# Copies innermost in the stack transfers, and gate rows from finished modulation columns, in a two-layer diffusion-transformer kernel

## The diff under test

Two things are changed. In `stack_traffic` the two access patterns of a stack transfer put the three copies inside the 24 rows of parts instead of around them, and the four heads of a group become one contiguous run; the 72 stack rows hold the same values in another order, the same order for QS and KS. In `gate_rows` a gate vector comes from one matmul of the finished modulation column (bias already added), spread over 128 columns, with the identity; before, it took one matmul of the condition with the weight block and one that added the bias. For that, the modulation columns of layer 1 are made in step 1 of the loop, and the gate rows in steps 0, 2 and 3.

```diff
@@ rooms_in_turns
-                if t < 3:
-                    use("M0", "gates", t)
-                if t == 3:
+                if t == 1:
                     use("M0", "mods", 1)
+                elif t < 4:
+                    use("M0", "gates", max(t - 1, 0))
@@ stack_traffic
-                sp.dma_start(QS[b][0:ROWS, G * g:G * (g + 1), :],
-                             bass.AP(rows.tensor, rows.offset, [[0, 3]] + [list(a) for a in rows.ap])
+                sp.dma_start(QS[b][0:ROWS, G * g:G * (g + 1), :].rearrange("r h t -> r (h t)"),
+                             bass.AP(rows.tensor, rows.offset, [[H * N, 3 * D], [0, 3], [1, w]])
                              ).then_inc(s_stack[b][g], 16)
                 rows = scr_k[b].rearrange("p d n -> (p d) n")[0:3 * D, g * w:(g + 1) * w]
-                one = [list(a) for a in rows.ap]
-                sp.dma_start(KS[b][0:ROWS, G * g:G * (g + 1), :],
-                             bass.AP(rows.tensor, rows.offset, [[D * H * N, 3]] + one)).then_inc(s_stack[b][g], 16)
+                sp.dma_start(KS[b][0:ROWS, G * g:G * (g + 1), :].rearrange("r h t -> r (h t)"),
+                             bass.AP(rows.tensor, rows.offset, [[H * N, 3 * D], [D * H * N, 3], [1, w]])
+                             ).then_inc(s_stack[b][g], 16)
@@ gate_rows
-                    pe.wait_ge(s_w[f"wmod{gl}"], 16)
-                    r = VECS["L0_b_mod" if gl == 0 else "L1_b_ada"] + gi
-                    dst = ps[:, (k % 4) * C:(k % 4 + 1) * C]
-                    pe.matmul(dst, silu_c[:, b:b + 1].broadcast_to([P, P]),
-                              W[f"wmod{gl}"][:, gi * C:(gi + 1) * C], start=True, stop=False)
-                    last = pe.matmul(dst, ident[0:NV, r:r + 1].broadcast_to([NV, P]), vecs[:, :],
-                                     start=False, stop=True)
+                    pe.wait_ge(s_mod, gl + 1)
+                    last = pe.matmul(ps[:, (k % 4) * C:(k % 4 + 1) * C],
+                                     mod[gl][:, gi, b:b + 1].broadcast_to([P, P]), ident[:, :], start=True, stop=True)
@@ TensorE, the loop of layer 0
-                        if t < 3:
-                            gate_rows(t)
-                        if t == 3:
+                        if t == 1:
                             mod_columns(1)
+                        elif t < 4:
+                            gate_rows(max(t - 1, 0))
```

## The computation

```python
# layer 0: x as (2, 512, 128), 16 heads of 8; the condition c gives shifts, scales and gates
c_proj = silu(c) @ W_mod + b_mod                      # 6 vectors of 128 per batch
shift_a, scale_a, gate_a, shift_m, scale_m, gate_m = split(c_proj, 6)
x_norm = ln(x) * (1 + scale_a) + shift_a
q, k, v = split(x_norm @ W_qkv + b_qkv, 3)            # full attention over 512 rows
attn = softmax(q @ k.T * scale) @ v                   # per head
x = x + gate_a * (attn @ W_proj + b_proj)
x = x + cross_attention(ln(x), context)               # 77 keys
x = x + gate_m * mlp(ln(x) * (1 + scale_m) + shift_m)
# layer 1: windows of 64 rows, top-16 cross attention, SwiGLU
m = silu(c) @ w_ada + b_ada                           # 9 vectors of 128, three of them gates
...
```

## Baseline

| quantity | value |
|---|---|
| median of 3 runs | 507.16 us (504.2 to 510.65) |
| the profiled execution's own time | 507.0 us |
| its span | 505.3 us |
| TensorE matmul busy | 383.8 us (76%) |
| VectorE busy | 303.5 us (60%) |
| ScalarE busy | 204.4 us (40%) |
| GpSimd busy | 109.4 us (22%) |
| mean granted TensorE clock | 0.814 of full speed |
| chain that ended last, by engine | PE 53%, DVE 24%, issue 10%, ACT 7%, DMA 3% |
| HBM read, written | 8.69 MB, 2.62 MB |

### Its profile

How to read it: one execution, slowest core, us unless ns; L and a number is a source line. 1 busy time by engine, 2 the same in 40 slices (tenths; PEclk the granted TensorE clock), 3 DMA queues, 4 the chain that set the end, 5 groups by cost and what they waited for, 6 DMA issues and landing times.

```text
span 505.3 us, 9017 instructions
## 1 busy us (share of the span) xinstructions
PE 383.8 (76%) x3346; PEld 227.0 (45%) x3346; DVE 303.5 (60%) x1279; ACT 204.4 (40%) x304; POOL 109.4 (22%) x128
## 2 busy tenths in 40 slices
PE   1957990079999899888997969897747657773976
PEld 1744540023223332566765554776335434452554
DVE  4362371059999881556655364323598999998232
ACT  1230000036666568355673313232244545553511
POOL 7044500070000010210012140001044344444010
PEclk9976555559999999989999978556687777877889
DMA  7121311400000000000000000000000000000000
GB/s 213 32 96 79 147 58 79 141 22 2 3 2 2 0 2 1 1 1 2 2 1 0 1 5 3 7 3 3 1 1 3 0 1 2 1 2 0 2 21 22
DMA packets 10667, 12.16 MB, mean 24 GB/s; under 512 B 2234, under 2 KB 8959, under 8 KB 10623
## 3 DMA queue, kind: packets, MB, share of 16 engines
q1 hardware_dynamic: 10325, 11.55, 6.9%
q0 software_dynamic: 256, 0.01, 0.0%
q10 hardware_dynamic: 42, 0.01, 0.0%
HBM read 8.69 MB, written 2.62 MB: 22 GB/s over the span
## 4 chain that ended last, share of the span: by engine, by line
PE 53%; DVE 24%; issue 10%; ACT 7%; DMA 3%; POOL 1%; SPq 1%; ACTq 0%; DVEq 0%
PE psum L1332 7%; PE psum L1392 5%; PE psum L1360 4%; PE psum L1345 4%; DVE left L1158 3%; DVE left L1165 3%; PE psum L1229 3%; PE psum L1491 3%; DVE mx L1103 2%; PE psum L1375 2%; DVE top L1155 2%; PE psum L1403 2%; DVE top L1162 2%; PE psum L1459 2%; PE psum L1415 2%
## 5 line engine op out<-in xcount | busy, mean ns | idle before, releaser
L1103 DVE TENSOR_REDUCE mx<-psum 128x1 f32<-128x512 f32 x128 | 80.3, 681 | 49.1 <-PE psum L1332 49.0
L717 ACT ACTIVATE big<-psum 128x1024 f32<-128x1024 f32 x64 | 62.3, 1022 | 71.4 <-PE psum L1345 71.1
L1345 PE MATMUL psum<-QS,KS 75*128 75x512 bf16 x128 | 39.4, 395 | 27.1 <-issue 26.7
L1332 PE MATMUL psum<-KS,QS 72*128 72x512 bf16 x128 | 52.4, 448 | 6.3 <-DMA KS<-scr_k 3.1
L547 POOL TENSOR_TENSOR rstd<-vareps,minus_half 128x4 f32<-128x4 f32 x12 | 12.2, 1020 | 197.6 <-DVE vareps L887 197.5
L1392 PE MATMUL psum<-kblk,qf 128*128 128x308 f32 x128 | 47.3, 502 | 1.1 <-DVE qf L1036 0.8
L1403 PE MATMUL psum<-ident,pr 128*77 128x128 f32 x256 | 39.5, 305 | 9.9 <-POOL pr L658 9.8
L1403 PEld LDWEIGHTS psum<-ident,pr 128*77 128x77 f32 x256 | 35.3, 170 | 18.0 <-POOL pr L658 13.3
L658 POOL TENSOR_TENSOR pr<-pr,early 128x616 f32<-128x616 f32 x16 | 23.9, 1492 | 56.1 <-ACT early L827 38.9
L1360 PE MATMUL psum<-big,V 128*9 128x512 f32 x256 | 34.3, 609 | 0.5 <-ACT big L717 0.5
L1332 PEld LDWEIGHTS psum<-KS,QS 72*128 72x128 bf16 x128 | 11.6, 103 | 49.7 <-DVE mx L1103 23.5
(11 more groups left out here) (193 smaller groups left out, 695.3 us busy)
## 6 DMA issues: line engine op xcount, KB each, us to landing
QS<-scr_q SPq DMA_DIRECT2D x8, 288.0 KB
KS<-scr_k SPq DMA_DIRECT2D x8, 288.0 KB
scr_q<-qp SPq DMA_DIRECT2D x2, 384.0 KB, 7.8
scr_k<-kp SPq DMA_DIRECT2D x2, 384.0 KB, 6.1
early<-in_L_xcond_w_ada_dram SPq DMA_DIRECT2D x1, 576.0 KB, 7.8
wmlp<-in_L_xcond_W_mlp_dram SPq DMA_DIRECT2D x2, 256.0 KB, 3.6
scr_k<-kp SPq DMA_DIRECT2D x2, 256.0 KB, 7.8
wm<-in_L_xcond_w_m_dram SPq DMA_DIRECT2D x1, 512.0 KB, 12.3
```

Source lines behind the costliest of these rows:

```text
L717: freed(act.activation(pT[:, u % 2, 1024 * half:1024 * (half + 1)], ps, ACT.Exp), "sT", 0, u, half)
L1103: freed(dve.tensor_reduce(mx[:, n % 3, NT * hh + q:NT * hh + q + 1], ps, AX_X, ALU.max), "max", t, q)
L1332: filled(pe.matmul(ps, QS[b][0:ROWS, h, q * P:(q + 1) * P], KS[b][0:ROWS, h, :], start=True, stop=True), "max", j, q)
L1345: last = pe.matmul(ps[:, t * N:(t + 1) * N], KS[b][0:ROWS + 3, h, kt * P:(kt + 1) * P], QS[b][0:ROWS + 3, h, :], start=True, stop=True)
```

## Measured

Faster: a run takes 7.2% less time than it did.

| quantity | before | after |
|---|---|---|
| median | 506.87 us (504.2 to 510.65) | 470.56 us (468.22 to 472.91) |
| the profiled execution's own time | 507.0 us | 472.4 us |
| its span | 505.3 us | 470.6 us |
| mean granted TensorE clock | 0.814 | 0.833 |

The ratio is 0.9279 with a 95% interval of 0.9195 to 0.9362: 36 us less. The medians are of four runs each, among them the three of before shown above.

What follows compares the result with a forecast made beforehand. The prediction took a transfer, not arithmetic, to bound the kernel around the change: first transposed scores at 103.65 - 3 - 7 + 1 - 26.7, 68 us, about 36 us earlier, plus 2 us for the clock, gave 469 us, range 460 to 478.

Steps and rivals of the forecast that it cites:

- The main cause of the gain: Stack transfers: 3 of 16 DMA engines at 79 GB/s before, work expected on about 12 after the change.
- The size of the speed-up: Stack transfers: one of 288 KB falls from 3.7 us to roughly 1 to 1.5 us.
- First failed term: TensorE's idle time before the first transposed scores: all 26.7 us go, as these wait only for their own maxima.
- Second failed term: TensorE's work before the wait: 3 us saved on the first stack, 7 on gate rows, about 1 given back.
- 3 us for the first stack: First stack's 9.87 us transfer shrinks until TensorE's earlier work, to about 40.7 us, limits it: 3 us saved.
- 7 us for the gate rows: Gate matmuls on the same chain: twenty of 0.72 us become ten, 7 us saved.
- less 1 us: The wait for the second layer's columns, moved up, gives back about 1 us.
- the first transposed scores at 68 us: Start of the first transposed scores: 103.65 - 3 - 7 + 1 - 26.7 gives 68 us, about 36 us earlier.
- the pipeline behind did shift as a whole: Everything behind the first transposed scores: a steady pipeline paced by TensorE and VectorE that shifts as a whole.
- The 2 us added for a higher clock: With idle stretches gone the granted clock may rise earlier, worth 0 to 6 us; 2 us of it taken.
- The rival, half the clock deep into the pipeline: Clock stays 0.50 into the earlier pipeline; seventeen steps, some 2.2 us more each, give about 512 us; slower: chance 0.01.

## Review

### Why the prediction was right, and where two of its terms were not

The prediction was 469 us in a range of 460 to 478; measured were 470.56. The main cause of the gain is the one it named: the transfers that bring the stacked rows ran on 3 of the 16 DMA engines and held back the small maximum rows issued after them, and they now run on up to 12. But the sum came out by luck: one term was too favourable, another too small, and they cancelled.

**The bound was a transfer queue.** Before, TensorE had the first maxima at 76.95 us and then stood still for 26.7 us; the maximum rows it needed were issued at 85.42 us, behind stack issues held up for 3.5 to 5 us each, and then queued on the DMA engines as well: one of them took 13.9 us from issue to landing, against a median of 1.7 for all such transfers. So 8.5 us of the wait lie ahead of the issue and 18.2 us behind its start. With the new gate rows but the old transfers TensorE was ready 12.4 us earlier, the wait grew from 26.7 to 38.6 us, and the kernel took 507.86 us, a ratio of 0.9993 (0.9962 to 1.0024) to the kernel before. With the new transfers but the old gate rows it took 476.63 us, a ratio of 0.937 (0.9317 to 0.9424). So the transfers are worth some 32 us by themselves (508.59 less 476.63), the gate rows nothing by themselves.

**It is the number of engines, not the place of the copies.** The old transfers showed a DMA share of 0.19 (3 of 16) and 79 GB/s. With each transfer split into three, one for each copy, rows in the old order but 24 rows outermost, the rate was 163 to 175 GB/s and the kernel took 474.2 us (one run). With the copies innermost but 21 rows outermost the share was 0.44 (7 of 16), the rate 161 GB/s, and the kernel took 480.69 us (one run), part of it for twice as many issues. The packets of the first three maximum rows, 48 of 256 bytes, show the same split (each of the three transfers is 16 packets). Before, 39 of them moved by 91.0 us and 9 only from 102.0 us on, as 13 free engines and 3 busy ones would have it; after the change 12 moved by 59.2 us and 36 from 63.2 us on, which fits 4 free and 12 busy. The Trainium skill (DMA: Bandwidth & Descriptors, "Why a DMA increments its semaphore by 16 and not by 1") says that the engines number the largest k of at most 16 that divides the slowest dimension of both access patterns; by it 3 and 72 rows give 3, 21 and 63 give 7, and 24 and 72 give 12. This case's shares agree for 3 and 7, and 0.76 to 0.77 in the run with one transfer for each copy (24 and 24 rows) agrees with 12.

**The size of the speed-up was a little high.** The prediction took 1 to 1.5 us for a 288 KB transfer in place of 3.7. At the 178 GB/s of the changed kernel (53 to 57 us) it is 1.66 us (294,912 bytes): up to four times the engines gave 2.3 times the rate.

**First failed term: the wait does not vanish.** The prediction subtracted all 26.7 us, as if the rows would be there when their maxima are through. Measured, 7.33 us stayed: the maximum rows are issued at 56.5 us and still queue behind batch 1's stack transfers, issued from 50.1 us on, so that they land 7.9 to 8.1 us after their issue. With the first group's rows issued ahead of that batch's transfers they landed in 1.7 us and the wait was gone, which shows what it was.

**Second failed term: the work ahead of the wait shrank by more.** The prediction gave 3 us for the first stack, 7 us for the gate rows, less 1 us. Measured, TensorE was through the first maxima at 58.74 us and not at 76.95, 18.2 us earlier. 4.5 us of it are the first stack (scores from 39.40 us, not 43.87): its transfer took 5.75 us and not 9.87. The step that failed is that twenty gate matmuls of 0.72 us become ten at the same cost. At a clock of 0.50 an old one took 0.72 us, while ten new ones in the run with the old transfers took 1.71 + 1.71 + 0.85 = 4.27 us, 0.43 each. From the start of the gate matmuls to the start of what follows them, over the three steps, it is 14.0 us before (45.44 to 51.07, 52.87 to 58.50 and 60.30 to 63.03) and 3.0 us in the changed kernel, partly at the full clock: 11 saved, not 7. Another 1.8 us are the modulation columns of layer 1, the same eighteen matmuls in 1.9 us instead of 3.7 where the clock stood at 1.00 and not at 0.50 (from 43.2 us after, from 64.8 us before).

**The two cancel, by luck.** The prediction had the first transposed scores at 68 us; they start at 66.07, because a wait that was 7.3 us too short in the sum met work that was 9.2 us too long in it. From there on the mechanism held: the last projection of layer 0's cross attention still comes 37.8 us earlier, so the pipeline behind did shift as a whole, as predicted. The 2 us added for a higher clock came in another place than expected. Ahead of the wait the clock was 1.00 from 38 to 45 us, 0.71 to 50 us and 0.92 to 53 us, where it had been 0.50 to 0.52 from 43.8 us on; the 1.8 us of the modulation columns and 1.3 us of the gate rows (4.27 less 3.0) give an estimate of 3 us, which is inside the 18.2 us. Behind the wait nothing was gained: 3 us of the lead went again between layer 0's cross attention and the end of layer 1, in stretches whose granted clock was lower than before the change (0.69 against 0.74 over the longest).

**The parts do not add.** The gate rows are worth 0 with the slow transfers and about 4 us with the fast ones (first transposed scores at 66.07 and not 70.11 us), out of 11.4 us by which TensorE is ready earlier (58.74 and not 70.11). The medians of 470.56 and 476.63 us are 6 us apart, but from different sessions, in which the kernel before took 506.87 and 508.59 us, and the two intervals of the ratio overlap. The rival, half the clock deep into the pipeline, did not come true at its size: the clock was 0.50 for the first 8 us of the transposed scores in both kernels and 1.00 in 74.5 to 90 us after the change. Its time was mis-added too: seventeen steps of 2.2 us are 37 us, which against a gain of 36 give about 509 us and not 512.

### What to carry to other kernels

Read the DMA share of a stretch as a number of engines: 0.19 is 3 of 16, and a leading dimension of 3, even one of mere copies, explains it here. Small transfers that gate the next stage queue behind large ones issued before them, so the price of a slow bulk transfer is read at the small transfer behind it, and making the engine that waits faster then gains nothing (ratio 0.9993 here). Before a wait is counted as gone, divide the bytes that are still queued ahead of it by the rate that will hold, and do not count its full length as gain: moving the first small transfers ahead of the large ones closed the last 7.3 us here and left 1.1 us at the end of layer 0's score pass, as the next small transfers then queued for up to 7.9 us, and nothing that shows in the time (ratio to the kernel before 0.9263 against 0.9279).

### What was not expected of the hardware

- The rate rises less than the number of DMA engines, with the same packets of 4 KB: 79 GB/s at a share of 0.19, 161 at 0.44, 178 at 0.63. For a busy engine that is 26 (79 / (0.19 x 16)), 23 and 18 GB/s. With one transfer for each copy it was 175 at 0.76, or 14. What holds the rate down was not tried.
- A transfer with a plain pattern of 24 rows took SyncE 0.36 us to issue, one of 72 rows with the copies in the pattern 0.76 us.
- Filling TensorE's idle time did not bring its full clock back sooner. In the changed kernel it stood idle from 58.74 to 66.07 us, and the clock was 1.00 from about 74 us; with that gap filled by scores, without a break from 54.63 us on, it ran at 0.50 until about 73 us. With the new transfers and the old gate rows TensorE was busy in 16.00 of the 16 us from 46 to 62 us and the clock stood at 0.50 all through; it was back at 1.00 in 78 to 80 us. What decides the moment was not tried.
- An f32 matmul of 128 x 128 with a broadcast column as the weights took 0.43 us at a clock of 0.50 in a row of its kind, against 0.72 us where two such matmuls with different sources alternated and added into one PSUM range. In the old form the first weight load of each matmul began 0.22 us after the last of the matmul before had ended; whether the accumulation or the change of source costs it was not tried.
